# Bank-wise merges of the diagonal score blocks, and weight splits at another place in VectorE's order

### Which function is being tuned?

```python
q = (x @ wq).reshape(Bb, Ll, H, HD).transpose(0, 2, 1, 3)
...
scores = jnp.einsum('bhqd,bhkd->bhqk', q, k) / jnp.float32(np.sqrt(HD))
amask = jnp.where((j >= i - W) & (j < i), jnp.float32(-10000000000.0), jnp.float32(0.0))
attn = jax.nn.softmax(scores + amask[None, None, :, :], axis=-1)
out = jnp.einsum('bhqk,bhkd->bqhd', attn, v).reshape(Bb, Ll, Dm)
```

### What was edited?

Merges into a "below" unit, and the first set's merge into its own unit, are done as two instructions of one bank each, and so are the exponentials of those units (four units in a group). The first split of a group moves from ahead of the merges of set 1 to a place behind the merges of set 3 of the group before; the second one stays between the merges of sets 1 and 2. SyncE issues the stores and the loads of weight blocks ahead of the first store of the group's sums.

```diff
@@ -89,10 +89,11 @@
 SOURCES = [source_of(a) for a in range(1, QP)]
 EXP_NO = {k: i for i, k in enumerate(k for k in range(UNITS) if k not in SOURCES)}
 NEXP = len(EXP_NO)
-MERGE_NO = {own_of(0): 0}
+BY_BANK = [own_of(0)] + [below_of(a) for a in range(1, QP)]
+MERGED = {own_of(0): 2}
 for _a in range(1, QP):
-    MERGE_NO[below_of(_a)], MERGE_NO[own_of(_a)] = 2 * _a - 1, 2 * _a
-NMERGE = len(MERGE_NO)
+    MERGED[below_of(_a)], MERGED[own_of(_a)] = 3 * _a + 1, 3 * _a + 2
+NMERGE = max(MERGED.values())
 
 
 def buffers():
@@ -516,11 +517,11 @@
                     load_raw(n, wexp, 0)
 
             def group_io(n, s, split, following, more):
-                store_acc(n, 0)
                 if split:
                     store_split(n)
                 if following:
                     load_next(n + 1)
+                store_acc(n, 0)
                 if more:
                     sp.wait_ge(s_ready, n * UNITS + UNITS)
                     load_pair(n + 2, s)
@@ -792,9 +793,17 @@
                     back, v = tenant_before(k, SLOT)
                     act.wait_ge(p_free, n * UNITS + (UNITS * (1 - back) + VALUE_NO[v] + 1))
                     act.wait_ge(s_ready, n * UNITS + (k + 1))
-                    if k in MERGE_NO:
-                        act.wait_ge(merged, n * NMERGE + (MERGE_NO[k] + 1))
                     score = ps[:, 2 * BUF[k]:2 * BUF[k] + 2, :]
+                    if k in BY_BANK:
+                        for bank in range(2):
+                            act.wait_ge(merged, n * NMERGE + (MERGED[k] - 1 + bank))
+                            last = nc.scalar.activation(
+                                prob[:, SLOT[k], 2 * bank:2 * bank + 2, :].rearrange("p h q -> p (h q)"), score[:, bank, :],
+                                ACT.Exp, scale=SCALE)
+                        last.then_inc(s_free, 1)
+                        continue
+                    if k in MERGED:
+                        act.wait_ge(merged, n * NMERGE + MERGED[k])
                     if k == source_of(0):
                         nc.scalar.activation(prob[:, SLOT[k], :, 0:P],
                                              score.rearrange("p b (h q) -> p (b h) q", q=QW)[:, :, 0:P], ACT.Exp,
@@ -954,29 +963,31 @@
                 dve.wait_ge(o_stored[qc], g * (16 * REP) + FIRST)
                 nc.vector.tensor_copy(osb[:, qc, :], ps[:, 6 + qc, :]).then_inc(acc_free, 1)
 
-            def half_of(k, right):
+            def half_of(k, right, banks):
                 part = slice(P, QW) if right else slice(0, P)
-                return ps[:, 2 * BUF[k]:2 * BUF[k] + 2, :].rearrange("p b (h q) -> p (b h) q", q=QW)[:, :, part]
-
-            def merge_left(g, a):
+                return ps[:, 2 * BUF[k] + banks.start:2 * BUF[k] + banks.stop, :] \
+                    .rearrange("p b (h q) -> p (b h) q", q=QW)[:, :, part]
+
+            def merge(into, source, right, keep, banks):
+                heads = 2 * (banks.stop - banks.start)
+                nc.vector.copy_predicated(half_of(into, right, banks),
+                                          keep[:, :].bitcast(I32).unsqueeze(1).to_broadcast([P, heads, P]),
+                                          half_of(source, right, banks)).then_inc(merged, 1)
+
+            def merge_first(g):
+
+                wait_apart(dve, s_free, g * NEXP + (BUFS + EXP_NO[source_of(0)] + 1))
+                wait_apart(dve, s_ready, g * UNITS + (own_of(0) + 1))
+                for bank in range(2):
+                    merge(own_of(0), source_of(0), True, keep_below, slice(bank, bank + 1))
+
+            def merge_pair(g, a):
 
                 wait_apart(dve, s_ready, g * UNITS + (below_of(a) + 1))
-                nc.vector.copy_predicated(half_of(below_of(a), False),
-                                          keep_own[:, :].bitcast(I32).unsqueeze(1).to_broadcast([P, REP, P]),
-                                          half_of(source_of(a), False)).then_inc(merged, 1)
-
-            def merge_right(g, a):
-
-                if a == 0:
-                    wait_apart(dve, s_free, g * NEXP + (BUFS + EXP_NO[source_of(a)] + 1))
+                for bank in range(2):
+                    merge(below_of(a), source_of(a), False, keep_own, slice(bank, bank + 1))
                 wait_apart(dve, s_ready, g * UNITS + (own_of(a) + 1))
-                nc.vector.copy_predicated(half_of(own_of(a), True),
-                                          keep_below[:, :].bitcast(I32).unsqueeze(1).to_broadcast([P, REP, P]),
-                                          half_of(source_of(a), True)).then_inc(merged, 1)
-
-            def merge_pair(g, a):
-                merge_left(g, a)
-                merge_right(g, a)
+                merge(own_of(a), source_of(a), True, keep_below, slice(0, 2))
 
             def split(n, p, into, stored):
 
@@ -993,15 +1004,22 @@
                 j, block = divmod(n * 2 + p - E * BLOCKS, BLOCKS)
                 return wr_all[:, j, block, 0, :], wr_all[:, j, block, 1, :]
 
-            def group(g, s, into, stored, more):
-
-                split(g, 0, into, stored)
+            def split_part(n, p):
+                if isinstance(n, int) and n >= SPLIT_PAIRS:
+                    split(n, p, lambda p: shared_place(n, p), 16 * SPLIT_PAIRS + FIRST)
+                else:
+                    split(n, p, lambda p: (w_staged[:, p, 0, :], w_staged[:, p, 1, :]), None)
+
+            def group(g, s, following, more):
+
                 merge_pair(g, 1)
-                split(g, 1, into, stored)
+                split_part(g, 1)
                 merge_pair(g, 2)
                 acc_out(g, 0)
                 merge_pair(g, 3)
-                merge_right(g + 1, 0)
+                if following:
+                    split_part(g + 1, 0)
+                merge_first(g + 1)
                 acc_out(g, 1)
                 if more:
                     stage_values(g + 2, s)
@@ -1009,12 +1027,14 @@
             stage_values(0, 0)
             stage_values(1, 1)
             dve.wait_ge(keep_ready, 2)
-            merge_right(0, 0)
-            with dve.Fori(0, SPLIT_PAIRS // 2) as it:
+            merge_first(0)
+            split_part(0, 0)
+            LOOPED = SPLIT_PAIRS // 2 - 1
+            with dve.Fori(0, LOOPED) as it:
                 for s in range(2):
-                    group(it * 2 + s, s, lambda p: (w_staged[:, p, 0, :], w_staged[:, p, 1, :]), None, True)
-            for n in range(SPLIT_PAIRS, NG - 1):
-                group(n, n % 2, lambda p: shared_place(n, p), 16 * SPLIT_PAIRS + FIRST, n + 2 < NG)
+                    group(it * 2 + s, s, True, True)
+            for n in range(2 * LOOPED, NG - 1):
+                group(n, n % 2, n + 1 < NG - 1, n + 2 < NG)
 
             def x_rows(c, t):
                 return xres[:, ds(c * TPC + t, 1), :].rearrange("p o d -> p (o d)")
@@ -1379,7 +1399,7 @@
                     pe.wait_ge(s_free, n * NEXP + (BUFS - back * NEXP + EXP_NO[v] + 1))
                 if v in (source_of(a) for a in range(QP)):
                     a = UNIT[v][0]
-                    pe.wait_ge(merged, n * NMERGE + (MERGE_NO[own_of(a)] + 1))
+                    pe.wait_ge(merged, n * NMERGE + MERGED[own_of(a)])
                 a, kt = UNIT[k]
                 for half in range(2):
                     r0 = half * HALF
```

### What does the profiler show before the change?

One profiled execution on the slowest core, in us unless ns is written; L12 is line 12 of the kernel. 1 busy time (PEld: TensorE's weight loads), 2 busy tenths in 40 slices (PEclk: granted clock), 3 DMA queues, 4 the chain that ended last, 5 costly groups with the idle time before them and its releaser, 6 DMA issues.

```text
span 1018.0 us, 23724 instructions
## 1 busy us (share of the span) xinstructions
PE 895.1 (88%) x7905; PEld 555.4 (55%) x7906; DVE 452.3 (44%) x744; ACT 584.3 (57%) x728; POOL 294.6 (29%) x422
## 2 busy tenths in 40 slices
PE   3849888889888888988896999999998899999994
PEld 1413333333333333333333898989787688888884
DVE  6733434332344333234426657484872333433331
ACT  2539898989898998989894232333222122222221
POOL 7004333324333332333330000000001544444442
PEclk9969999999999999999998899999999899999997
DMA  4352345554434555422112020601005883655521
GB/s 138 94 166 98 129 163 193 193 185 174 136 139 140 189 193 193 176 83 81 39 49 72 1 62 21 216 21 40 2 4 208 268 239 72 196 134 140 159 37 21
DMA packets 42089, 123.74 MB, mean 122 GB/s; under 512 B 7616, under 2 KB 23104, under 8 KB 35904
## 3 DMA queue, kind: packets, MB, share of 16 engines
q1 hardware_dynamic: 31568, 110.78, 31.6%
q0 software_dynamic: 7008, 9.70, 5.4%
q10 hardware_dynamic: 3472, 2.76, 0.8%
HBM read 74.06 MB, written 49.15 MB: 121 GB/s over the span
## 4 chain that ended last, share of the span: by engine, by line
PE 56%; ACT 21%; DVE 9%; issue 8%; DMA 3%; SPq 2%; POOLq 1%; ACTq 0%; POOL 0%; DVEq 0%
ACT arena L803 18%; PE ps L1571 11%; PE ps L1386 11%; PE ps L1403 9%; PE ps L1499 8%; PE ps L1590 6%; PE ps L1512 4%; PE ps L1581 2%; PE ps L1450 1%; DMA wr_all<-w_scr 1%; DVE ps L973 1%; DVE ps L964 1%; ACT arena L799 1%; SPq L433 1%; PE ps L1468 1%
## 5 line engine op out<-in xcount | busy, mean ns | idle before, releaser
L803 ACT ACTIVATE arena<-ps 128x1024 f32<-128x1024 f32 x448 | 419.4, 1041 | 40.8 <-DVE ps L964 20.8
L1403 PE MATMUL ps<-arena 128*32 128x256 f32 x4096 | 275.5, 386 | 0.0
L668 POOL TENSOR_SCALAR_AFFINE_SELECT arena<-arena 128x512 f32<-128x512 f32 x240 | 166.8, 704 | 352.6 <-ACT arena L803 230.4
L1386 PE MATMUL ps<-arena 64*128 64x512 bf16 x1024 | 175.6, 387 | 62.3 <-ACT arena L803 39.3
L1403 PEld LDWEIGHTS ps<-arena 128*32 128x32 f32 x4096 | 105.8, 109 | 111.5 <-issue 64.7
L1386 PEld LDWEIGHTS ps<-arena 64*128 64x128 bf16 x1024 | 46.5, 93 | 219.1 <-ACT arena L803 154.3
L1571 PE MATMUL ps<-wr_all,x2T 128*128 x648 | 146.2, 366 | 7.1 <-issue 4.0
L1571 PEld LDWEIGHTS ps<-wr_all,x2T 128*128 128x128 f32 x648 | 106.6, 190 | 29.7 <-issue 15.2
L1499 PE MATMUL ps<-x2T,wr_all 128*128 (+1 forms) x480 | 118.1, 398 | 2.4 <-DVE arena L1075 2.4
L1499 PEld LDWEIGHTS ps<-x2T,wr_all 128*128 128x128 f32 x480 | 89.8, 192 | 20.6 <-DVE arena L1075 2.8
L973 DVE COPY_PREDICATED ps<-keep_below,ps 128x512 f32<-128x512 int32 x64 | 44.4, 694 | 119.0 <-ACT arena L799 102.3
(11 more groups left out here) (178 smaller groups left out, 732.4 us busy)
## 6 DMA issues: line engine op xcount, KB each, us to landing
w_scr<-wr_all SPq DMA_DIRECT2D x24, 1280.0 KB, 6.6
wr_all<-w_scr SPq DMA_DIRECT2D x24, 1280.0 KB, 5.7
raw<-w_experts SPq DMA_DIRECT2D x24, 640.0 KB, 9.4
arena<-q_scr SPq DMA_DIRECT2D x64, 64.0 KB
o_scr<-arena SPq DMA_DIRECT2D x128, 32.0 KB, 1.6
arena<-o_scr SPq DMA_DIRECT2D x16, 256.0 KB, 4.1
raw<-w_shared SPq DMA_DIRECT2D x6, 640.0 KB, 6.0
q_scr<-parts SPq DMA_DIRECT2D x8, 384.0 KB, 2.9
```

Of the source, the lines that this page charges most:

```text
L668: nc.gpsimd.affine_select(out=dst, in_=src, compare_op=ALU.is_ge if own else ALU.is_gt, fill=0.0, base=0, pattern=[[0, REP], [-1 if own el ...
L803: nc.scalar.activation(prob[:, SLOT[k], :, :].rearrange("p h q -> p (h q)"), score.rearrange("p b x -> p (b x)"), ACT.Exp, scale=SCALE).th ...
L1386: last = nc.tensor.matmul(ps[:, 2 * BUF[k] + half, :], kst[r0:r0 + HALF, s, kt * P:(kt + 1) * P], qst[r0:r0 + HALF, s, :, a * QW:(a + 1) * ...
L1403: last = nc.tensor.matmul(ps[32 * h:32 * h + 32, 6 + qc, a % 2 * QW:(a % 2 + 1) * QW], vst[:, s, kt, :], prob[:, SLOT[k], h, :], start=(no ...
```

### How fast was the old version?

| what | value |
| --- | --- |
| time, median of 3 runs | 1017.58 us (1016.98 to 1020.88) |
| profiled execution | 1019.64 us, its span 1018.0 us |
| busy over the span | PE 88%, ACT 57%, DVE 44%, POOL 29% |
| exponentials of whole units (L803) | 448, 1041 ns each, 40.8 us idle before them, 20.8 us of it waiting for merges at L964 |
| copy of a split (L986), 150 to 460 us | 821 ns each |
| subtraction of a split (L988), 150 to 460 us | 1706 ns each |
| merge (L964 and L973), 150 to 460 us | 694 ns each, 128 x 512 |
| in 330 to 410 us | ACT busy 72.13 us of 80, PE 70.93, DVE 31.41 |

### What did the forecast say?

ScalarE was taken to bound attention. Gains of 11.9 us (moved split) and 3.5 us (first set), less 0.8 us for halving, made 14.6 us, lowered to 13.6 for TensorE: 1004 us, between 998 and 1011.

### Did it help?

The edit saved 1.8% of the run time.

The kernel takes 1000.19 us (median of 4 runs, 999.42 to 1002.57), and the kernel before, with one more run of it beside these, 1019.23 us. The ratio is 0.9818, with a 95% interval of 0.9802 to 0.9834: about 18.5 us faster.

The account below looks back on a forecast made before the run.

Parts of the forecast that it names:

- The moved split saves 0.79 us in each of 15 groups: Ahead of set 1: moving the split to VectorE's idle time removes 0.79 us of ScalarE waiting a group, 11.9 us.
- The first set's gap closes for 2.7 us net: First set: banked merging closes ScalarE's 0.23 us gap, 3.5 us in 15 groups, less 0.8 us for half exponentials.
- The price of halving: Masked units' exponentials: two halves cost 0.05 us more than a whole one, 0.8 us in the first set.
- The forecast's 0.93 us for a whole one: ScalarE in attention: a whole exponential is followed by the next after about 0.93 us, a half after 0.49.
- Banks bring nothing in sets 1 to 3: Sets 1 to 3: no gain from banks; idle time only moves from the below unit to the own one.
- TensorE may give back 1 us: Attention: TensorE, busy 70.93 of 80 us, may give some back, so 14.6 us was lowered to 13.6.
- the 14.6 us of the sum: Attention, 15 groups: 11.9 us from the split plus 3.5 from the first set, less 0.8 for halving.
- What follows attention shifts with it: Stages behind attention: they should start earlier along with attention's end; no separate size was given.
- Slower, at about 1040 us: First set's merge: held if the moved split waits for its block's load, 2.4 us a group; chance of slower 0.05.

### Why was the prediction right, and where its sizes were off?

The main cause of the 18.5 us is the order on VectorE, with SyncE's transfers moved to suit it. In the changed kernel without any bank-wise work the first 15 of the 16 groups of attention took 429.44 us, against 440.67 us before: 11.2 us of the 14.8 us that they gained with the whole change. With the split alone put back ahead of the merges of set 1 they took 434.82 instead of 425.87 us, 9.0 us more; it is less than 11.2 because the banks win back 0.22 us a group where a merge is late. Before, the split ended 0.56 us after ScalarE had run out of work (286.70 against 286.14 us), and the merge that ScalarE needed stood behind it. The banks make the rest, in the first set alone.

- *The moved split saves 0.79 us in each of 15 groups, 11.9 us.* The mechanism is shown, and the size nearly so: 11.2 us. By the order alone, without banks, 14 groups went from 411.88 to 400.43 us, 0.82 us each. The first group had no such gap to lose: set 1 waited only 0.28 us there before, and the group took 28.79 us, and 29.01 us with the new order.
- *The first set's gap closes for 2.7 us net.* Right, a little small: banks everywhere against none made 3.6 us in the 15 groups. In the 14 behind the first it was 0.21 us each, where 0.18 was forecast; the other 0.6 us lie in the first group, where TensorE's mean granted clock was 0.91 with banks and 0.88 without. The price of halving was put too low: two halves back to back took 0.97 us (273.47 to 274.44), and a whole exponential is followed by the next after 0.90 (274.44 to 275.34), so the extra is 0.07 us and not 0.05. The forecast's 0.93 us for a whole one is a run's length divided by its count, which takes in the tail of the last.
- *Banks bring nothing in sets 1 to 3, since the own unit's merge sets when ScalarE goes on.* Shown for the new order: with banks in the first set only the 15 groups took 425.73 us, with banks in all sets 425.87. The idle time ahead of the below unit did fall, from 0.49 to 0.23 us, and came back ahead of the own unit, as 0.12 us of idle time (280.44 to 280.56) and as halves that no longer run into the next exponential. It doesn't hold where a merge is late: with the split back ahead of set 1 the own unit there came 1.99 us after ScalarE ran dry, and 2.21 us without banks.
- *TensorE may give back 1 us.* It gave nothing back in attention: the 15 groups got 14.8 us shorter, the 14.6 us of the sum and a little more. This deduction was wrong. That the sum comes within 0.2 us is partly luck, as the moved split gave 0.7 us less than forecast and the first set 0.9 us more.
- *What follows attention shifts with it.* Mostly. From the last group's start to the end the kernel took 504.1 us before and 501.8 after. These 2 us, and the 1 us held back for TensorE, are most of the distance between the forecast 1004 us (range 998 to 1011) and the measured 1000.2. No cause in the change was found for these 2 us. In six profiled kernels that differ only in attention this part took between 498.3 and 504.6 us. One wait of TensorE for gathered rows in the routed experts was 3.5 us before, 1.2 after, 2.9 without banks and absent in two others. How much of the remainder belongs to the change stays open: the medians differ by 19.0 us, and attention explains 14.8 of it in the profiled executions.
- *Slower, at about 1040 us, if the moved split had to wait for its block.* The way was real, but the prediction didn't say what keeps it away, which is the third part of the change. With SyncE's store of the sums put ahead of the weight transfers again, and everything else as changed, the kernel took 1080.4 us. The term was sized as one split of 2.4 us a group; measured were 6.7 us a group in 12 groups. ScalarE waited 5.1 us for the block to land and be split, and then ran behind a TensorE at half its clock.

### What carries over to other kernels?

When an engine that isn't the bottleneck follows one written order, look at what stands ahead of each instruction that the bottleneck waits for, and move long work to where the engine idles; then move its transfers by as much, or the wait only changes its name. Splitting a step in two to start its consumer early pays only where nothing later in the same chain sets the restart: here it was worth 0.21 us a group at one unit and nothing at three others that looked alike. And if an experiment's total disagrees with its timeline, sum the stage that was changed before believing the total: without banks the kernel's median was 9.1 us longer, but the stage itself only 3.6 us.

One wait of the same kind is left. In the last group two reciprocals on VectorE stand ahead of the merges of set 3, and ScalarE waits 1.81 us for these (2.08 us before, and 0.23 us at the sets that nothing holds up). VectorE, and then ScalarE, after the change:

```profile
518.10 3.35 DVE L1051 RECIPROCAL arena<-arena 128x256 f32<-128x256 f32 x2
521.37 0.73 DVE L973 COPY_PREDICATED ps<-keep_own,ps 128x256 f32<-128x256 int32 x2
```

```profile
521.89 1.09 ACT L800 ACTIVATE arena<-ps 128x512 f32<-128x512 f32 x2 [1.81 <-DVE ps L973]
```

No run moved the reciprocals, so what that would give is not shown.

### What did the hardware show that wasn't expected?

**Splits and masks get in each other's way.** Two masks of GpSimd that start during a split, and two that don't, after the change:

```profile
288.44 1.22 POOL L669 TENSOR_SCALAR_AFFINE_SELECT arena<-arena 128x512 f32<-128x512 f32 x2 [0.16 <-POOL arena L669]
...
295.86 2.26 POOL L669 TENSOR_SCALAR_AFFINE_SELECT arena<-arena 128x512 f32<-128x512 f32 x2 [0.17 <-POOL arena L669]
```

The pair took 2.26 us beside the split at 294.38 and 1.22 us without one, and the split's subtraction 1.80 us where masks ran and 1.49 us where none did, as with the first split of the kernel before. Before, only the second split met masks; at its new place the first one does too, so the mean mask rose to 819 ns from 704. ScalarE's timeline shows no wait for it. The Trainium skill says in SBUF — State Buffer, "Who interferes with whom", that VectorE instructions with two SBUF inputs contend with GpSimd instructions that read SBUF, and that the order of issue decides which one is blocked. These lengths agree with it: the subtraction has two such inputs, and the pair of masks, which started behind it, ended 1.08 us after the subtraction's end at 297.04.

**A short stall costs twice.** In the kernel with the store of the sums first, TensorE stood still for 5.1 us, and the 6 us behind that ran at a granted clock of 0.50 (1.2 GHz); from its second group to its fifteenth the mean granted clock was 0.92, against 1.00 in the changed kernel. The Trainium skill, in TensorE: Matmul & The Clock Gate, Part 1, puts it so: "the default state is throttled, and activity releases the throttle"; the drop after the idle stretch agrees.
